# ScalarE, not GpSimd, issues the stores of the value tiles

### What does this kernel compute?

```
h = max(layernorm(x), 0)
v = (h @ W.T).reshape(n, 8, 64)
e = leaky_relu(e_src[:, None, :] + e_dst[None, :, :], 0.2)     # e_src, e_dst: v with a_src, a_dst
alpha = softmax(where(adj + eye > 0, e, -inf), axis=1)
x = x + einsum('ijh,jhd->ihd', alpha, v).reshape(n, 512)
# layer 1: mean over neighbours, three matrix products, relu, residual
```

### What was edited?

The stores leave GpSimd's program, which keeps a load of a bias row and one copy. ScalarE issues the store of tile t - 1 after the high part of tile t, and the last one after the loop. ScalarE also waits once, ahead of the loop, for the padding columns.

```diff
--- before.py
+++ after.py
@@ -417,16 +417,10 @@
                 nc.gpsimd.memset(parts[:, :, :, s_ * VS + VP:s_ * VS + VP + 1], 1.0).then_inc(pad_set, 1)
                 nc.gpsimd.memset(parts[:, :, :, s_ * VS + VP + 1:(s_ + 1) * VS], 0.0).then_inc(pad_set, 1)
             pool.wait_ge(b_in, 32)
-            pool.wait_ge(pad_set, 4)
-
-            for t in range(NT):
-                pool.wait_ge(lo_ready, t + 1)
-                pool.wait_ge(hi_ready, 2 * (t + 1))
-                pool.dma_start(vals[:, :, t, :].rearrange("h p v -> p h v"), parts[:, t % 4]).then_inc(vals_out[t % 4], 16)
-                if t == B_FREE - 3:
-                    pool.wait_ge(h_ps, B_FREE)
-                    pool.dma_start(bc_row, b_comb.rearrange("(o f) -> o f", o=1).to_broadcast([P, F])).then_inc(bc_in, 16)
-                    nc.gpsimd.tensor_copy(bwide, bcol.unsqueeze(2).to_broadcast([P, 2 * FC, P])).then_inc(wide, 1)
+
+            pool.wait_ge(h_ps, B_FREE)
+            pool.dma_start(bc_row, b_comb.rearrange("(o f) -> o f", o=1).to_broadcast([P, F])).then_inc(bc_in, 16)
+            nc.gpsimd.tensor_copy(bwide, bcol.unsqueeze(2).to_broadcast([P, 2 * FC, P])).then_inc(wide, 1)
 
         def first_vector(dve):
             step = [0]
@@ -659,14 +653,23 @@
             for s in range(2):
                 nc.scalar.activation(den[:, :, :, s, 0].rearrange("p t h -> p h t"), (bp, bm)[s], ACT.Copy,
                                      scale=1.0 / LSCALE).then_inc(den_hi, 1)
+            def store_values(t):
+                act.wait_ge(lo_ready, t + 1)
+                act.wait_ge(hi_ready, 2 * (t + 1))
+                act.dma_start(vals[:, :, t, :].rearrange("h p v -> p h v"), parts[:, t % 4]).then_inc(vals_out[t % 4], 16)
+
             act.wait_ge(den_lo, 2)
+            act.wait_ge(pad_set, 4)
             for t in range(NT):
                 high(t)
+                if t >= 1:
+                    store_values(t - 1)
                 if t % 3 < 2 and t // 3 < KB:
                     n = 2 * (t // 3) + t % 3
                     act.wait_ge(packed, n + 1)
                     dst, src = packed_words(n)
                     nc.scalar.activation(dst, src, ACT.Copy).then_inc(stage_ready, 1)
+            store_values(NT - 1)
             act.wait_ge(fused_copied, FC)
             for n in range(FC, FIRST_LATE):
                 fused_out(act, n)
```

### What did one profiled run look like?

One profiled execution on the slowest core, in us unless ns is written; L12 is line 12 of the kernel. 1 busy time (PEld: TensorE's weight loads), 2 busy tenths in 40 slices (PEclk: granted clock), 3 DMA queues, 4 the chain that ended last, 5 costly groups with the idle time before them and its releaser, 6 DMA issues.

```text
span 1768.7 us, 49582 instructions
## 1 busy us (share of the span) xinstructions
PE 1701.2 (96%) x21282; PEld 1319.3 (75%) x21282; DVE 1517.8 (86%) x1866; ACT 1189.1 (67%) x1463; POOL 51.2 (3%) x83
## 2 busy tenths in 40 slices
PE   5799999999999999999999999999999999999998
PEld 5544499999999999999999999974444444444443
DVE  7899699999999999999999999976665876667764
ACT  4644599999999999899999999867776100001100
POOL 0023100000000000000000000000000000000000
PEclk7799999999999999999999999999999999999999
DMA  8299475555565555755544653316555444444420
GB/s 289 52 346 381 161 267 166 182 165 182 158 242 182 157 175 167 273 166 182 161 139 141 226 148 88 106 56 199 166 163 142 134 117 103 105 119 119 113 71 30
DMA packets 191134, 289.12 MB, mean 163 GB/s; under 512 B 80384, under 2 KB 113664, under 8 KB 181824
## 3 DMA queue, kind: packets, MB, share of 16 engines
q1 hardware_dynamic: 172960, 244.62, 44.0%
q0 software_dynamic: 9360, 34.87, 5.6%
q10 hardware_dynamic: 8720, 8.41, 1.4%
HBM read 219.50 MB, written 68.35 MB: 163 GB/s over the span
## 4 chain that ended last, share of the span: by engine, by line
PE 69%; DVE 22%; issue 5%; DMA 2%; ACT 2%; DVEq 0%; ACTq 0%; SPq 0%
PE PS L1030 39%; PE PS L1389 21%; PE PS L1327 6%; DVE arena L929 4%; DVE arena L935 4%; DVE arena L193 2%; DVE arena L913 2%; DMA vals_dram<-arena 2%; PE PS L261 2%; DVE arena L585 1%; DVE fused L1443 1%; DVE fused L443 1%; DVE region L1088 1%; PE PS L204 1%; DVE arena L1219 1%
## 5 line engine op out<-in xcount | busy, mean ns | idle before, releaser
L1030 PE MATMUL PS<-arena 128*128 128x130 f16 (+1 forms) x16384 | 941.7, 220 | 10.9 <-issue 9.5
L1030 PEld LDWEIGHTS PS<-arena 128*128 128x128 fp8e4 x16384 | 933.4, 98 | 12.5 <-issue 12.5
L855 ACT ACTIVATE arena<-arena,bias_j 128x1024 fp8e4<-128x1024 f32 x768 | 808.4, 1142 | 9.0 <-DVE arena L929 7.8
L929 DVE TENSOR_TENSOR arena<-arena,region 128x1024 int32<-128x1024 int32 x256 | 312.1, 1219 | 18.9 <-ACT arena L855 7.4
L935 DVE TENSOR_TENSOR arena<-arena,region 128x1024 int32<-128x1024 int32 x256 | 311.8, 1218 | 0.0
L1498 ACT ACTIVATE region<-PS 128x512 f32<-128x512 f32 x64 | 38.2, 597 | 350.0 <-PE PS L1389 348.7
L1389 PE MATMUL PS<-arena,fused 128*128 128x512 f16 x1024 | 223.6, 379 | 2.9 <-DVE fused L1443 2.9
L1389 PEld LDWEIGHTS PS<-arena,fused 128*128 128x128 fp8e4 x1024 | 100.1, 98 | 124.0 <-issue 3.4
L913 DVE TENSOR_SCALAR arena<-arena,negd_j 128x1024 uint8<-128x1024 f32 x256 | 191.4, 748 | 0.0
L1327 PE MATMUL PS<-fused,region 128*128 128x512 f16 x768 | 170.8, 379 | 0.3 <-ACT region L1256 0.3
L1389 PE MATMUL PS<-arena,region 128*128 128x512 f16 x768 | 168.5, 379 | 1.4 <-DVE region L1472 1.4
(11 more groups left out here) (156 smaller groups left out, 1160.2 us busy)
## 6 DMA issues: line engine op xcount, KB each, us to landing
arena<-vals_dram SPq DMA_DIRECT2D x256, 272.0 KB, 3.4
arena<-in_adj_dram SPq DMA_DIRECT2D x64, 1024.0 KB, 5.5
vals_dram<-arena POOLq DMA_DIRECT2D x32, 544.0 KB, 8.1
arena<-s_rows_dram SPq DMA_DIRECT2D x32, 512.0 KB, 4.6
maskT_dram<-region SPq DMA_DIRECT2D x8, 2048.0 KB, 11.2
region<-maskT_dram SPq DMA_DIRECT2D x16, 1024.0 KB, 9.6
region<-x_self_dram POOLq DMA_DIRECT2D x32, 512.0 KB, 5.0
attn_dram<-arena SPq DMA_DIRECT2D x32, 256.0 KB, 5.2
```

The lines of the kernel that those rows point to most:

```text
L855: last = nc.scalar.activation(stp[:, n % SRING, j, :].bitcast(FP8), srow[:, r % 2, :], ACT.Relu, bias=bias_j[:, h, t:t + 1], scale=BIG, sa ...
L929: nc.vector.tensor_tensor(words(mp[:, n % RING]), words(stp[:, n % SRING]), mask_words(b, g), ALU.bitwise_and).then_inc(mp_ready, 1)
L1030: last = nc.tensor.matmul(PS[:, k, o:o + n], branch[:, g % RING, j, q // 2 * P:(q // 2 + 1) * P].bitcast(FP8), vt[:, t, v:v + n], start=fi ...
```

### What were the times without the change?

| what | value |
|---|---|
| time, median of 3 runs (lowest, highest) | 1775.79 us (1770.53, 1777.86) |
| the profiled execution's own time; its span | 1770.67 us; 1768.7 us |
| busy share of the span: PE, DVE, ACT, POOL | 96%, 86%, 67%, 3% |
| 119 to 131 us: DVE, ACT, POOL busy; DMA | 11.50, 5.78, 3.34 of 12 us; 368 GB/s |
| 150 to 160 us: DVE, ACT, POOL busy; DMA | 8.69, 4.54, 3.87 of 10 us; 384 GB/s |
| 170 to 180 us: DVE, ACT, POOL busy; DMA | 9.50, 5.25, 2.94 of 10 us; 395 GB/s |
| 180 to 218 us: DVE, ACT, POOL busy; DMA | 24.49, 21.39, 3.55 of 38 us; 155 GB/s |

### What was expected?

The prediction took VectorE, about 95% busy, and full DMA engines to bound the value tiles. About 7 us for fewer stores in flight plus 5 to 8 us for small pieces, some 14 us, gave 1789 us, range 1772 to 1812.

### Did it help?

The kernel now needs 0.63% more time.

The changed kernel takes 1784.29 us (median of 8 runs, 1781.53 to 1788.27), the kernel before 1773.49 us in the same comparison: a ratio of 1.0063, 95% interval 1.0051 to 1.0074, so 10.8 us or 0.6% slower. The profiled execution took 1787.98 us with a span of 1786.0 us, at the upper end of its runs; that of the kernel before took 1770.67 us, at the lower end of its own. So the traces show a larger loss than the medians do: the span is 17.3 us longer, the median 10.8.

What follows compares the result with a forecast made beforehand.

Steps and rivals of the forecast that it cites:

- VectorE sets the pace, ScalarE's wait for stores uses up its slack, and there is almost nothing to win: Value tiles, 85 to 180 us: VectorE about 95% busy, ScalarE waiting 38.1 us for stores, four buffers just enough.
- Three stores in flight in place of four cost about 7 us in the last nine tiles: Last nine tiles, without a cast: at least 9.9 / 3 = 3.3 us a tile instead of 2.46, losing about 7 us.
- Small pieces on the hardware queue cost 10 to 15% more engine time, 5 to 8 us: Stores in 544 B pieces on the hardware queue: 10 to 15% more DMA time on 17.8 MB, 5 to 8 us.
- The end of the stage passes through the weight products to the rounds: End of the value tiles feeds weight products, then rounds, so both losses reach the end: some 14 us.
- The way to no loss is a store that lands in 5.2 us: Strongest way to no loss: stores land in 5.2 us, 2.3 us a tile, VectorE sets the pace, about 1774 us.

### Why was the prediction right, and which of its terms were not?

The prediction was 1789 us, 13 us slower, with a range of 1772 to 1812; measured were 1784.29 us, 10.8 us slower. The direction held and the size roughly, but the weight lay on the wrong term. That the sum came so near is partly luck: one term was too large, the other left out what counts most.

The main cause of the measured loss is the size of the store's packets on ScalarE's hardware queue. The software queue wrote a tile in 128 packets of 4352 B, the hardware queue writes it in 1024 packets of 544 B, and while both queues are busy the two get packet for packet: from 158 to 178 us, 2548 packets of loads with 6.24 MB and 2621 of stores with 1.40 MB, where the stores had moved 3.85 MB in 20 us before. That the packet size is the cause is shown by the changed kernel with the values laid out so that a store writes 4352 B in one piece: it took 1771.57 us, and the same layout with GpSimd as issuer 1771.23 us, while the original layout loses 10.8 us by the same move of the issue. That it acts through the share of turns is read from the packet counts, and from the total rate, which was 396 GB/s in those 20 us, 393 before the change: the engines moved as much, but not the stores.

- "VectorE sets the pace, ScalarE's wait for stores uses up its slack, and there is almost nothing to win": right. VectorE was 95% busy and waited 1.3 us for the high part, so a store that lands later passes on: it waited 16.7 us in the changed kernel. When the stores landed in 6.3 us and ScalarE's wait fell to 19.4 us, only some 2 us were won.
- "Three stores in flight in place of four cost about 7 us in the last nine tiles": this step did not hold for the changed kernel. With GpSimd as issuer and only the position moved, the kernel took 1778.07 us, 4.2 us more; so the effect exists on the software queue. But with five buffers, which give back the fourth store in flight, the changed kernel took 1783.40 us, 0.9 us less than with four and within the noise, and where stores were written in one piece, ScalarE as issuer, with three in flight, took 0.3 us more than GpSimd with four. The step took the landing of 8.2 us as fixed, while it hangs on what else is in the queues: it rose to a median of 15.0 us in one kernel and fell to 6.3 us in the other.
- "Small pieces on the hardware queue cost 10 to 15% more engine time, 5 to 8 us": the right place and too small. By the time that their packets took from 95 to 175 us, a megabyte of stores held the 16 engines for 3.9 us in place of 2.9, a third more, waits beside other traffic included. And the step counted only a rate; the share of turns was left out. With all loads cut small as well, the packets of both queues were level (5839 against 5840) and the stores doubled their bytes to 3.13 MB in 20 us, but the total rate fell from 396 to 357 GB/s and the time was 1782.51 us. So there the better share was paid for with the rate.
- "The end of the stage passes through the weight products to the rounds": right. In the profiled execution the rounds began 18.0 us later and the span was 17.3 us longer.
- "The way to no loss is a store that lands in 5.2 us": this is nearly what the store of one piece did, 6.3 us and 1771.57 us. It needed the other layout, not the other queue.

Not foreseen was that an issue can hold its engine: two of ScalarE's took about 3 us. With the mask copy moved ahead of the issue, TensorE's wait for it fell from 9.9 to 0.2 us and the kernel took 1783.84 us, so the late mask copies were not the cause. With five buffers, though, the hold is the wait that counts: ScalarE waited only 6.5 us for stores to land, but single issues took up to 6.5 us, and VectorE waited 11.1 us for the high part. Whether such a hold would cost time without a lack of turns behind it was not tried.

The Trainium skill says in DMA: Bandwidth & Descriptors, section Queues, rings and completion order, that each DMA engine goes round-robin between the queues for which it has work, a whole packet at a time. By that rule the traces agree where both queues are loaded: 5839 packets against 5840 with all loads cut small, 2548 against 2621 in the changed kernel, 936 against 935 with five buffers. Where the stores went out in packets of 4352 B the counts were not level, 1004 against 1493 before the change and 1175 against 2844 with one piece and ScalarE as issuer, and no run shows whether the stores' queue was empty in between.

What stays open: under the weight loads, from 158 to 178 us, the total rate did not fall, so the loss there is one of share. Ahead of them, from 95 to 150 us, it was 321 GB/s in the changed kernel, 355 before and 350 with five buffers, and there turns and rate were not separated. In the profiled execution of the changed kernel 5.9 us of the loss arose between tiles 0 and 18, with five buffers none; the runs do not tell how that part varies from one execution to the next. The late issue cost 4.2 us on the software queue and 0.3 us, within the noise, where stores were written in one piece; what it costs beside small packets was not measured by itself. A run with the weight loads held back was not made.

### What carries over to other kernels?

Before a DMA moves from the software queue to a hardware queue, work out the length of its contiguous pieces on both sides: in these runs that was its packet size there, 544 or 4352 B, and beside a busy queue of larger packets it set the share of bytes that the stores got. Where a store gates a ring of buffers, lay out its target so that a partition's data is one piece; the later loads in small pieces cost nothing here that the totals show. An in-flight formula with the landing time held fixed holds only as long as the traffic beside it stays the same.

### What did the runs show of the hardware?

- The same copy of 128 partitions, 8 pieces of 544 B each, took 144 packets on the software queue and 1040 on ScalarE's hardware queue. With 4352 B in one piece it took 144 on either. The Trainium skill states in DMA: Bandwidth & Descriptors, section SWDGE vs HWDGE vs iDMA, that a packet may hold several descriptors. The software queue's 144 packets for 1024 pieces agree with that.
- By packet time (share times 80 us, 95 to 175 us), a megabyte of stores held 16 engines for 2.9 us on the software queue (50.6%, 13.92 MB), 3.9 us in packets of 544 B on the hardware queue (50.8%, 10.53 MB) and 2.4 us in one piece on the same queue (42.6%, 14.00 MB), or on the software queue (42.9%, 13.98 MB). These times contain waits beside other traffic.
- GpSimd's issue took 0.885 us with eight pieces and 0.533 us with one; ScalarE's 0.366 and 0.326 us undisturbed. With stores of 1024 packets waiting behind the weight loads ScalarE's took up to 3.0 us (6.5 us with five buffers), with stores of 144 packets 0.39 us at most. That a full queue holds the issue would fit; no run shows it.
